# A decoder layer on one core: query copies by DMA, the last block of a unit normalised on VectorE, and a new dealing of projections and small operations

### Which function is being tuned?

```python
x = x + attn(layernorm(x))       # the part that the change touches
x = x + xattn(layernorm(x), ctx) # B, S, H = 4, 1024, 1024
x = x + ffn(layernorm(x))

def attn(h):                     # NH = 16 heads of HD = 64
    q, k, v = proj(Wq), proj(Wk), proj(Wv)
    q = q * cos + rotate_half(q) * sin
    k = k * cos + rotate_half(k) * sin
    scores = einsum('bhqd,bhkd->bhqk', q, k) / sqrt(HD)
    probs = softmax(where(causal, -inf, scores))
    return einsum('bsh,oh->bso', einsum('bhqk,bhkd->bhqd', probs, v), Wo)
```

### What was edited?

The copies of the queries' high parts for the other head go from VectorE to the DMA queue of SyncE. The fourth query block of each unit (index 3, the longest) is divided by its row sum on VectorE, right after the reciprocal. The 144 projection matmuls of a pair are dealt to the 24 steps by a table in place of six to each step, and a chain may begin or end within any step. The steps of rotary scaling, adding, splitting, value transposes, weight loads and layer-norm moments are changed, and the orders of SyncE and GpSimd are written by steps.

```diff
-    PER = NS // NC
+    TERMS = 3 * HB
-    SCALED_AT = {False: (5, 9, 15, 18), True: (5, 9, 17, 21)}
-    ADDED_AT = {False: (6, 10, 16, 19), True: (6, 10, 18, 21)}
-    HI_AT = {False: (6, 10, 16, 20), True: (6, 10, 18, 21)}
-    LO_AT = {False: (7, 11, 17, 21), True: (7, 11, 19, 22)}
-    TWIN_AT = {False: {15: 1, 22: 3}, True: {15: 1, 22: 3}}
-    V0_AT = {False: 21, True: 15}
-    V1_AT = 3
-    W_AT = {4: (1, 4), 5: (1, 5), 18: (2, 0), 19: (2, 1), 22: (2, 2), 23: (2, 3)}
+    SHARE = {False: [6, 6, 6, 6, 5, 3, 9, 7, 6, 6, 6, 6, 11, 13, 2, 6, 5, 2, 5, 4, 7, 6, 6, 5], True: [8, 8, 8, 6, 6, 6, 6, 6, 6, 6, 6, 8, 7, 9, 6, 6, 6, 6, 4, 4, 4, 4, 4, 4]}
+    SCALED_AT = {False: (4, 8, 13, 17), True: (5, 10, 14, 20)}
+    ADDED_AT = {False: (5, 10, 14, 19), True: (6, 11, 17, 20)}
+    HI_AT = {False: (6, 10, 17, 19), True: (7, 11, 20, 21)}
+    LO_AT = {False: (7, 11, 18, 20), True: (8, 12, 21, 21)}
+    V0_AT = {False: 23, True: 15}
+    V1_AT = 1
+    W_AT = {2: (1, 4), 6: (1, 5), 15: (2, 0), 18: (2, 1), 22: (2, 2), 23: (2, 3)}
+    ON_DVE = (3, )
...
+    def share(p, s):
+        before = sum(SHARE[at_border(p)][:s])
+        return [(n // TERMS, n % TERMS) for n in range(before, before + SHARE[at_border(p)][s])]
+    def ended(p, s):
+        return [c for c, n in share(p, s) if n == TERMS - 1]
...
+            def twin_queries(j, p, n):              # SyncE
+                half = chains_of(p)[turns_of(p)[n]][1]
+                a = slice(half * HALF, half * HALF + HALF)
+                sp.wait_ge(qk_hi_ok, START + j * 4 + n + 1)
+                sp.dma_start(raw(q_hi[HD:P, 0, a]), raw(q_hi[0:HD, 0, a])).then_inc(twin_ok, 16)
+                sp.dma_start(raw(q_hi[0:HD, 1, a]), raw(q_hi[HD:P, 1, a])).then_inc(twin_ok, 16)
...
             def split_queries(j, g):                # TensorE
                 pe.wait_ge(qk_lo_ok, START + j * 4 + 2 * g + 2)
-                pe.wait_ge(twin_ok, START + j * 2 + g + 1)
+                pe.wait_ge(twin_ok, START + (j * 2 + g + 1) * 32)
...
                     if kb == 0:
-                        pe.wait_ge(norm_ok, START + j * NQ + GQ * (u + 1))
+                        pe.wait_ge(norm_ok, START + (j * NU + u + 1) * (GQ - len(ON_DVE)))
+                        pe.wait_ge(norm_late, START + (j * NU + u + 1) * len(ON_DVE))
...
             def normalise(j, u, i):                 # ScalarE
+                if i in ON_DVE:
+                    return
...
-            def twin_queries(j, p, n):              # VectorE
-                half = chains_of(p)[turns_of(p)[n]][1]
-                a = slice(half * HALF, half * HALF + HALF)
-                dve.wait_ge(qk_hi_ok, START + j * 4 + n + 1)
-                dve.tensor_copy(q_hi[HD:P, 0, a], q_hi[0:HD, 0, a])
-                dve.tensor_copy(q_hi[0:HD, 1, a], q_hi[HD:P, 1, a]).then_inc(twin_ok, 1)
...
             def invert(j, u, i):                    # VectorE
                 dve.reciprocal(inv_sum[:, n:n + 1], row_sum[:, n:n + 1]).then_inc(inv_ok, 1)
+                if i in ON_DVE:
+                    h, g = UNITS[u]
+                    keys = P * (GQ * g + i + 1)
+                    dve.wait_ge(inv_ok, START + j * NQ + n + 1)
+                    stand_alone(dve, passed)
+                    dve.tensor_scalar(probs[g][:, i, 0:keys], probs[g][:, i, 0:keys], inv_sum[:, n:n + 1], 1.0,
+                                      ALU.mult, ALU.mult).then_inc(norm_late, 1)
```

More of the change, by code:

```diff
@@ L134, in self_attention @@
     BORDER = [(K, 0), (Q, 0), (V, 0), (K, 1), (Q, 1), (V, 1)]
-    SCALED_AT = {False: (5, 9, 15, 18), True: (5, 9, 17, 21)}
-    ADDED_AT = {False: (6, 10, 16, 19), True: (6, 10, 18, 21)}
-    HI_AT = {False: (6, 10, 16, 20), True: (6, 10, 18, 21)}
-    LO_AT = {False: (7, 11, 17, 21), True: (7, 11, 19, 22)}
-    TWIN_AT = {False: {15: 1, 22: 3}, True: {15: 1, 22: 3}}
-    V0_AT = {False: 21, True: 15}
-    V1_AT = 3
-    W_AT = {4: (1, 4), 5: (1, 5), 18: (2, 0), 19: (2, 1), 22: (2, 2), 23: (2, 3)}
+    SHARE = {False: [6, 6, 6, 6, 5, 3, 9, 7, 6, 6, 6, 6, 11, 13, 2, 6, 5, 2, 5, 4, 7, 6, 6, 5], True: [8, 8, 8, 6, 6, 6, 6, 6, 6, 6, 6, 8, 7, 9, 6, 6, 6, 6, 4, 4, 4, 4, 4, 4]}
[6 more added lines that the diff above has]
+    W_AT = {2: (1, 4), 6: (1, 5), 15: (2, 0), 18: (2, 1), 22: (2, 2), 23: (2, 3)}
     XN = GQ
-    X_AT = {6: ((13, 14), (16, 17), (18, 19), (20, 22)), 7: ((2, 3), (4, 5), (6, 7), (8, 9))}
-    MOMENTS_AT = {6: {4: 0, 6: 1, 8: 2, 10: 3, 16: 4, 20: 5, 23: 6}, 7: {3: 7}}
+    ON_DVE = (3, )
+    X_AT = {6: ((12, 13), (16, 17), (18, 19), (20, 23)), 7: ((0, 3), (4, 5), (6, 7), (8, 9))}
+    MOMENTS_AT = {6: {2: 0, 4: 1, 6: 2, 11: 3, 15: 4, 22: 5, 23: 6}, 7: {3: 7}}
     RAWS = 2
@@ L252, in self_attention @@
         s_ok, max_ok, exp_ok = m.sem("s_ok"), m.sem("max_ok"), m.sem("exp_ok")
-        inv_ok, norm_ok, pv_ok = m.sem("inv_ok"), m.sem("norm_ok"), m.sem("pv_ok")
+        inv_ok, norm_ok, norm_late, pv_ok = (m.sem(n) for n in ("inv_ok", "norm_ok", "norm_late", "pv_ok"))
         o_half, o_ok, o_out = m.sem("o_half"), m.sem("o_ok"), [m.dma_sem(f"o_out{i}") for i in range(2)]
@@ L313, in _ @@
                 load_w(0, 0, t - XS + RAWS)
[L314 to L321, removed]
+            def twin_queries(j, p, n):
[4 more added lines that the diff above has]
+                sp.dma_start(raw(q_hi[0:HD, 1, a]), raw(q_hi[HD:P, 1, a])).then_inc(twin_ok, 16)
             def attention(b, p, more, last, first=False):
-                j = b * NP + p
-                c = turns_in(p)
+                j, border = b * NP + p, at_border(p)
                 if more and p == NP - 2:
@@ L328, in attention @@
                         load_next(b, t)
[L329 to L357, removed]
+                for s in range(NS):
+                    if not last:
+                        for n in range(4):
+                            if s == HI_AT[border][n] and chains_in(p)[turns_in(p)[n]][0] == Q:
+                                twin_queries(j + 1, p + 1, n)
+                    if more and p == NP - 2:
+                        for t in range(GQ):
+                            if s == X_AT[p][t][1]:
+                                load_next(b, t + XN)
+                    if s in W_AT:
+                        ahead, i = W_AT[s]
+                        ahead, i = (ahead, i + RAWS) if i + RAWS < NC else (ahead + 1, i + RAWS - NC)
+                        if exists(j + ahead):
+                            load_w(j + ahead, p + ahead, i)
+                    if not last:
+                        for c in ended(p, s):
+                            if c in turns_in(p):
+                                turn_halves(j + 1, c, turns_in(p).index(c))
@@ L358, in _, with prologue @@
+            def prologue():
+                turn_halves(0, 0, 0)
+                turn_halves(0, 1, 1)
+                twin_queries(0, 0, 1)
+                turn_halves(0, 3, 2)
+                load_w(1, 1, 0)
+                load_w(1, 1, 1)
+                turn_halves(0, 4, 3)
+                twin_queries(0, 0, 3)
+                for i in range(RAWS, NC):
+                    load_w(1, 1, i)
+            for_pairs(sp, prologue, attention, lambda: None)
             for k in range(RAWS):
@@ L403, in attention @@
                 j = b * NP + p
[L404 to L432, removed]
+                for s in range(NS):
+                    if s in W_AT and exists(j + W_AT[s][0]):
+                        rest_of_w(j + W_AT[s][0], W_AT[s][1])
+                    if s == 1 and not first:
+                        store(b if p else b - 1, (p - 1) % NP, NU - 1)
+                    for u in range(NU - 1):
+                        if s == steps_from(u + 1) + 1:
+                            store(b, p, u)
+                    if more and s in MOMENTS_AT.get(p, {}):
+                        ln1(b + 1, MOMENTS_AT[p][s])
             def drain():
@@ L460, in project @@
                     xs, ws = ((xt_hi, w_hi), (xt_hi, w_lo), (xt_lo, w_hi))[term]
-                    mm = pe.matmul(out[:, :], ws[:, kind, k, :], xs[:, k, a], start=(n == 0), stop=(n == 3 * HB - 1))
-                if steps[-1] == 3 * HB - 1:
+                    mm = pe.matmul(out[:, :], ws[:, kind, k, :], xs[:, k, a], start=(n == 0), stop=(n == TERMS - 1))
+                if steps[-1] == TERMS - 1:
                     mm.then_inc(qkv_ok, 1)
@@ L497, in prologue @@
                     stand_alone(pe, passed)
-                    project(0, 0, c, range(3 * HB), ps_o if c % 2 else ps_qkv)
+                    project(0, 0, c, range(TERMS), ps_o if c % 2 else ps_qkv)
                     if c < 2:
@@ L535, in attention @@
                     h, g = UNITS[u]
-                    c, place = divmod(s, PER)
+                    done = not last and ended(p, s)
                     if kb == 0:
-                        pe.wait_ge(norm_ok, START + j * NQ + GQ * (u + 1))
+                        pe.wait_ge(norm_ok, START + (j * NU + u + 1) * (GQ - len(ON_DVE)))
```

(28 more changed lines are left out.)

### What does the profiler show before the change?

How to read it: one execution, slowest core, us unless ns; L and a number is a source line. 1 busy time by engine, 2 the same in 40 slices (tenths; PEclk the granted TensorE clock), 3 DMA queues, 4 the chain that set the end, 5 groups by cost and what they waited for, 6 DMA issues and landing times.

```text
span 7709.8 us, 118231 instructions
## 1 busy us (share of the span) xinstructions
PE 7148.1 (93%) x37743; PEld 5881.9 (76%) x37744; DVE 3972.6 (52%) x7056; ACT 3523.7 (46%) x6510; POOL 1815.6 (24%) x1602
## 2 busy tenths in 40 slices
PE   7998888898996899995799999999999999999999
PEld 5776776776775778784688888888888888888887
DVE  5666667666665443445444444444444444444444
ACT  4666676666665222120244444444444444444443
POOL 1122113113110000000233333333333333333333
PEclk9999999999998999996899999999999999999999
DMA  2111111112111222221465555556556565556555
GB/s 66 45 55 51 44 55 51 44 45 60 45 46 58 79 69 85 76 67 36 123 176 170 161 161 161 161 161 165 161 155 165 161 181 160 159 163 162 162 161 150
DMA packets 303596, 858.60 MB, mean 111 GB/s; under 512 B 42080, under 2 KB 83552, under 8 KB 303328
## 3 DMA queue, kind: packets, MB, share of 16 engines
q0 software_dynamic: 98928, 365.58, 20.3%
q1 hardware_dynamic: 204400, 489.67, 19.5%
HBM read 614.84 MB, written 206.70 MB: 107 GB/s over the span
## 4 chain that ended last, share of the span: by engine, by line
PE 52%; DVE 0%; POOL 0%; issue 0%; DMA 0%; ACT 0%; DVEq 0%; POOLq 0%
PE ps_gu L1932 10%; PE ps_gu L1934 10%; PE ps_gu L1933 10%; PE ps_y L1932 5%; PE ps_y L1934 5%; PE ps_y L1933 5%; PE ps_xe L1952 3%; PE ps_xe L1961 1%; PE ps_l L1941 1%; PE ps_h L2044 0%; DVE logits L2206 0%; DMA x_rows<-rows,gather_s 0%; DVE xs_lo L2252 0%; DVE at_hi L2199 0%; POOL x_rows L1869 0%
## 5 line engine op out<-in xcount | busy, mean ns | idle before, releaser
L1932 PE MATMUL ps_gu<-xs_hi,gu_hi 128*128 128x512 f32 x3072 | 1213.5, 395 | 7.3 <-DVE gu_lo L2291 7.3
L1934 PE MATMUL ps_gu<-xs_hi,gu_lo 128*128 128x512 f32 x3072 | 1207.0, 393 | 0.0
L1933 PE MATMUL ps_gu<-xs_lo,gu_hi 128*128 128x512 f32 x3072 | 1204.4, 392 | 0.0
L1911 POOL TENSOR_TENSOR dn_lo<-raw_w,dn_hi 128x512 fp32r<-128x512 f32 x384 | 485.0, 1298 | 947.0 <-ACT dn_hi L2114 947.0
L1932 PEld LDWEIGHTS ps_gu<-xs_hi,gu_hi 128*128 128x128 f32 x3072 | 577.8, 188 | 130.4 <-DVE gu_lo L2291 7.7
L461 PE MATMUL ps_qkv<-xt_hi,w_hi 128*128 128x512 f32 x1512 | 639.8, 423 | 37.7 <-ACT proj L614 30.0
L1933 PEld LDWEIGHTS ps_gu<-xs_lo,gu_hi 128*128 128x128 f32 x3072 | 578.1, 188 | 124.8
L1934 PEld LDWEIGHTS ps_gu<-xs_hi,gu_lo 128*128 128x128 f32 x3072 | 577.6, 188 | 125.3
L1932 PE MATMUL ps_y<-dn_hi,hs_hi 128*128 128x512 f32 x1536 | 628.6, 409 | 0.0
L893 DVE TENSOR_TENSOR pt_lo<-ps_t,pt_hi 128x512 fp32r<-128x512 f32 (+3 forms) x768 | 426.6, 555 | 391.9 <-ACT pt_hi L713 376.9
L644 ACT ACTIVATE probs<-ps_s,neg_max 128x128 f32<-128x128 f32 (+7 forms) x512 | 379.5, 741 | 506.6 <-DVE neg_max L824 505.7
(11 more groups left out here) (326 smaller groups left out, 15577.1 us busy)
## 6 DMA issues: line engine op xcount, KB each, us to landing
raw_w<-w_gu SPq DMA_DIRECT2D x384, 512.0 KB, 4.2
raw_w<-w_down SPq DMA_DIRECT2D x192, 512.0 KB, 6.3
w_raw<-wqkv SPq DMA_DIRECT2D x192, 256.0 KB, 2.7
turned<-proj SPq DMA_DIRECT2D x512, 64.0 KB, 2.0
out<-residual SPq DMA_DIRECT2D x36, 512.0 KB, 2.6
attn_out<-out_t POOLq DMA_DIRECT2D x128, 128.0 KB, 2.3
residual<-x SPq DMA_DIRECT2D x32, 512.0 KB, 5.3
stage<-attn_out SPq DMA_DIRECT2D x32, 512.0 KB, 5.8
```

Source lines behind the costliest of these rows:

```text
L1911: pool.tensor_tensor(dn_lo[:, f, a], raw_w[:, f, a], raw(dn_hi[:, f, a]), ALU.subtract).then_inc(dn_lo_ok, 1)
L1932: pe.matmul(out, a_hi, w_hi, start=first, stop=False)
L1933: pe.matmul(out, a_hi, w_lo, start=False, stop=False)
L1934: return pe.matmul(out, a_lo, w_hi, start=False, stop=last)
```

### How fast was the old version?

| | before |
|---|---|
| time, median of three runs | 7708.29 us |
| the profiled execution's own time | 7711.42 us |
| its span | 7709.8 us |
| TensorE matmul busy | 7148.1 us (93%) |
| VectorE busy | 3972.6 us (52%) |
| ScalarE busy | 3523.7 us (46%) |
| GpSimd busy | 1815.6 us (24%) |
| TensorE busy from 1000 to 1400 us | 353.10 of 400 us |
| TensorE clock granted in the same stretch | 0.96 |

### Faster or slower?

Faster: a run takes 1.4% less time than it did.

| | before | after |
|---|---|---|
| time, median | 7707.65 us (4 runs) | 7600.51 us (4 runs, 7593.61 to 7604.16) |
| span of the profiled execution | 7709.8 us | 7591.9 us |
| self-attention, first to last output tile | 2350.0 us | 2234.0 us |
| mean granted TensorE clock, whole span | 0.969 | 0.975 |
| TensorE busy, whole span | 7148.1 us | 7089.7 us |

The ratio is 0.9858, with a 95% interval of 0.9841 to 0.9875: 109 us (96 to 123) are gone. Of the span's 118 us, 116 lie between the first and the last output tile of self-attention.

The account below looks back on a forecast made before the run. TensorE was taken to bound self-attention, standing still between matmuls mostly for other engines' small operations. Gains of 60 us (copies), 20 us (fourth block) and 10 us (dealing) sum to 90 us, giving 7620 us, range 7530 to 7705 us.

Parts of the forecast that it names:

- the main mechanism: Self-attention: with the query copies off VectorE's order, TensorE's largest wait, 84.1 us in 30 times, should go.
- The copies, counted at 60 us of the 84.1: TensorE's wait for query copies on VectorE in self-attention: 84.1 us should go, 60 us of it gained.
- the 24 us counted: Part of the 84.1 us copy wait not gained: remaining queries and split tile come only about a microsecond earlier on VectorE.
- The fourth block on VectorE, counted at 20 us: First transposes of each unit: ScalarE relieved of 117 us, gaining 20 of the 50.2 us wait for normalised probabilities.
- the 79 counted: Normalising the fourth blocks adds about 79 us to VectorE, against 53 us of copies taken away.
- the way to the other side: VectorE's 79 us all delay the tile chain, uneven dealing returns 60 us as waits: near 7770 us; slower, chance 0.11.
- The new tables, counted at 10 us: Self-attention projections dealt more to where TensorE waited, fewer elsewhere: 10 us gained, half from the bank's 30.0 us.
- the 5 us counted: TensorE's 30.0 us wait for the emptied projection bank: half of the new dealing's 10 us comes from it.

### Why was the prediction right?

The prediction was 7620 us, in a range from 7530 to 7705 us, and faster at 0.84. It came out at 7600.5 us: the direction and the main mechanism were right, and the gain of 109 us was larger than the 90 us forecast.

**The main cause of the outcome** is that the copies of the queries left VectorE's late steps. With the rest of the change in place and the copies put back there, the kernel took 7695.7 us, 13 us less than before in place of 109. The wait of the scores for the copies was 84.1 us in 30 times before and is 15.6 us in 6 times; with the copies put back TensorE's waits were 61 us longer in all than in the whole change, and its busy time 44 us.

**The copies, counted at 60 us of the 84.1.** Alone they gave 51 us, on top of the other two parts 96 us. The prediction took off a share because the rest of the queries comes only a microsecond earlier; that was right, and larger than the 24 us counted: with the copies alone the scores waited 49.1 us for that rest. What the prediction left out is the clock. After a 2.69 us wait for the copy the next 3.6 us ran at a granted clock of 0.58, so a wait can cost more than its own length. Between the two kernels TensorE's waits fell by 58 us and its busy time, for the same matmuls, by 56 us; the time at the lower clock fell from 160 to 68 us in self-attention, which puts at most 46 us of it down to the clock, half of the difference. With the copies alone the waits fell by 30 us and the busy time by 23.

**The fourth block on VectorE, counted at 20 us from the wait for normalised probabilities.** It gave 25 us alone and 32 us as the last part, near the count, but in part by another way, and so far by luck. Its price was as forecast: the blocks take 78.8 us on VectorE (0.75 and 0.49 us each) against the 79 counted, though the rows that the count is taken from give 76. With this part alone ScalarE's busy time in self-attention fell by 103 us, a little less than the 117 us of the blocks. In the whole change a unit's first transposes still wait 45.1 us for the normalised blocks, where it was 54.2 us before; most of this stands in a row of the view of waits that names nobody, but the waits end right behind VectorE's normalisation. With all blocks on ScalarE and the rest of the change the same transposes waited 77.5 us; but VectorE's normalisation brings 25.0 us for the split tile behind it, so that they gain some 7 us there. The larger part, 16 us, is that the relieved ScalarE empties the projection bank sooner: its wait was 25.9 us with all blocks on ScalarE and is 9.9 us. So the way to the other side that the prediction named, VectorE's normalisation ahead of the split of the next tile, is real, but small. The wait for the split tile ahead of the product with the values, which went from 26.8 to 70.2 us, is not its work: the tables alone raised it to 75.1 us, the fourth block alone left it at 20.4 us.

**The new tables, counted at 10 us: the term that was mis-sized.** They gave 38 us alone and 20 us as the last part. The prediction looked for the gain in the waits, half of it in the bank's 30.0 us, and not at the steps of the small operations. The bank's wait fell to 25.6 us with the tables alone, by about the 5 us counted; it takes the relieved ScalarE as well to bring it to 9.9 us. In neither measurement do TensorE's waits get shorter in all: 262 us with the tables alone against 254 before, and 196 us in the whole change against 192 without the tables. What falls is TensorE's busy time, by 35 and by 19 us. With the tables alone at most 29 of the 35 us are the clock, as the wait for the copies fell from 84.1 to 48.1 us and most of its pieces from 2.7 to 0.8 us; this is put down to the earlier split of the queries, though no run showed that by itself. Of the 19 us at most 2 are the clock, and the rest stays open. The rest of the queries is no longer held up by GpSimd, its second half taking 0.69 us on average against 1.07 us before, but the rest of the keys now is: its first half takes 1.00 us against 0.76 us.

**The parts do not add up.** Tables and fourth block gave 38 and 25 us alone and 13 us together while the copies stood in steps 15 and 22. There the tables make GpSimd work on weights, and the first copy took 1.08 us in place of 0.42. Moved to the steps right after the rest of the queries, still on VectorE, the copies cost only 25 us against the DMA queue: 7625.1 us. So most of what the queue seems to save in the full change is that the copies no longer have to find a free step, and the smaller part is VectorE's time. Every one of these gains includes what the orders of SyncE and GpSimd written by steps give, as no run had them alone.

That the split of the queries alone was what the copies lacked is shown to be wrong: with the copies by DMA and that split a step earlier the kernel took 7656.9 us, against 7659.1 us with the copies alone, because the wait passed to the split tiles. Which of the tables gives the 20 to 38 us stays open; they were not tried one by one. Six waits of 2.6 us for the DMA remain at the borders of batches, where the queries are split in step 21 and read in step 23.

### What carries over to other kernels?

Where TensorE is the bound, a wait of some microseconds can cost more than its length: look at the matmuls behind it, and see whether they are slower than those before it. When a wait seems to vanish from the view of waits, look at the rows that name nobody, and at what ended just before them. Before an operation is moved away, see what stands right before it on its engine, since the wait passes there first; and when steps are dealt out anew, set the steps of VectorE's operations on SBUF against those of GpSimd. When parts are measured alone, measure them also as the last part: here the copies gave 51 us one way and 96 the other.

### What did the runs show of the hardware?

VectorE and GpSimd hold each other up. With the copies on VectorE in steps 15 and 22 of the new tables, a copy of 64x512 takes 0.42 us, and 1.08 to 1.18 us in the 48 times that GpSimd subtracts weights beside it; in the kernel before, the second subtraction of the queries' rest, with both inputs in SBUF, took 1.68 us at 1066.05 in place of 0.69, next to a subtraction of GpSimd from 1065.77 that took 1.41 us in place of 1.28. The splits of the tiles, which read one input from PSUM, were not lengthened: the longest of 763 took 0.69 us after the change, where 66 of them run beside GpSimd's subtractions. The Trainium skill says on the page "GPSIMD Engine Reference", section "Key points", that GpSimd shares its SBUF interfaces with VectorE, in contention with VectorE's instructions in a 2-port mode or with two SBUF inputs. The traces agree for the subtraction with two SBUF inputs, at 1.68 against 0.69 us; the copy has one input, and that it runs in such a mode is not shown by a run here, only that it is held up.

A wait does not always cost clock. In the whole change two waits of 2.64 us for the DMA were followed by a first matmul of 0.79 us in one case and 0.49 us in the other; the granted clock of the next 2.8 us was 0.50 in the first and 1.00 in the second:

```profile
1172.80 0.79 PE L467 MATMUL ps_s<-k_hi_lo,q_hi 128*128 128x512 f32 x1 [2.64 <-DMA q_hi<-q_hi]
```

```profile
1744.07 0.49 PE L467 MATMUL ps_s<-k_hi_lo,q_hi 128*128 128x512 f32 x1 [2.64 <-DMA q_hi<-q_hi]
```

Of the six waits for the DMA, 2.55 to 2.66 us each, five were followed by a stretch at the lower level; what sets the sixth apart is not shown.
